# A two-layer graph convolution: the first layer's ReLU, second weight product and fp16 split move into the aggregation rounds

**Profiler page.** The page is one execution under the profiler, slowest core; times in us unless marked ns, Lnnn a source line. Parts: engine busy times, 40 slices in busy tenths (PEclk is TensorE's granted clock), DMA queues, the critical chain, the costliest instruction groups (busy, mean ns, idle before and its releaser), DMA issues.

```text
span 3021.4 us, 68918 instructions
## 1 busy us (share of the span) xinstructions
PE 2683.3 (89%) x21976; PEld 2167.9 (72%) x21977; DVE 1692.2 (56%) x3617; ACT 932.5 (31%) x1818; POOL 271.6 (9%) x218
## 2 busy tenths in 40 slices
PE   3873999999999999998599999995599999999998
PEld 2761777777777777776498888885477777777776
DVE  9996788787877878774423323334133333333333
ACT  1333444444444444446411111111122222222221
POOL 0000000000000000000002012203111211211212
PEclk9995999999999999999799999997799999999999
DMA  3000221121211212121266566656221221221121
GB/s 116 0 1 7 74 74 72 70 76 70 76 70 71 75 70 76 70 76 41 56 175 186 161 204 185 184 159 246 71 32 32 32 32 31 33 32 31 33 32 25
DMA packets 163865, 238.37 MB, mean 79 GB/s; under 512 B 19867, under 2 KB 159420, under 8 KB 163056
## 3 DMA queue, kind: packets, MB, share of 16 engines
q1 hardware_dynamic: 136026, 203.50, 21.2%
q0 software_dynamic: 20736, 27.32, 5.1%
q10 hardware_dynamic: 7020, 6.40, 0.6%
HBM read 124.74 MB, written 113.06 MB: 79 GB/s over the span
## 4 chain that ended last, share of the span: by engine, by line
PE 68%; DVE 15%; issue 12%; DVEq 2%; ACT 1%; DMA 1%; POOL 1%; ACTq 0%; POOLq 0%; SPq 0%
PE ps L971 26%; PE ps L1123 16%; PE ps L1140 9%; PE ps L942 3%; PE ps L954 3%; PE ps L1132 2%; DVE late L1473 2%; PE ps L932 2%; DVE late L1385 2%; DVE hid L1379 2%; DVE late L1396 2%; DVE late L1414 2%; DVE w L1309 1%; PE ps L926 1%; PE ps L884 1%
## 5 line engine op out<-in xcount | busy, mean ns | idle before, releaser
L971 PE MATMUL ps<-w 128*128 128x256 f16 x9604 | 1147.6, 277 | 32.4 <-DVE tick L1637 32.0
L971 PEld LDWEIGHTS ps<-w 128*128 128x128 f16 x9604 | 937.0, 100 | 154.4 <-issue 32.9
L1123 PE MATMUL ps<-w,tiles 128*128 x1696 | 507.0, 451 | 2.9 <-DVE hid L1810 2.3
L1473 DVE TENSOR_TENSOR late<-late,w 128x1792 bf16<-128x1792 bf16 (+1 forms) x392 | 381.3, 985 | 129.7 <-PE ps L954 122.5
L1123 PEld LDWEIGHTS ps<-w,tiles 128*128 128x128 f32 x1696 | 321.7, 190 | 155.9 <-issue 4.9
L746 ACT CAST w<-ps 128x896 f16<-128x896 f32 x343 | 310.7, 906 | 153.7 <-PE ps L954 143.7
L714 ACT ACTIVATE tiles<-ps 128x392 bf16<-128x392 f32 x294 | 186.0, 632 | 453.1 <-PE ps L932 452.9
L1140 PE MATMUL ps<-late,hid 114*128 x1272 | 298.1, 384 | 3.5 <-DVE tiles L1838 3.5
L632 POOL DMA_INDIRECT expert_lists<-late,pos_i x98 | 98.5, 1005 | 2015.0 <-DVE pos_i L1754 1987.3
L1810 DVE TENSOR_TENSOR hid<-hid,ps 128x684 f32<-128x684 f32 x106 | 91.9, 867 | 329.6 <-PE ps L1132 294.3
L1140 PEld LDWEIGHTS ps<-late,hid 114*128 114x128 f32 x1272 | 234.1, 191 | 34.3 <-issue 4.1
(11 more groups left out here) (230 smaller groups left out, 2616.2 us busy)
## 6 DMA issues: line engine op xcount, KB each, us to landing
cells<-w SPq DMA_DIRECT2D x343, 224.0 KB, 1.9
w<-cells SPq DMA_DIRECT2D x343, 224.0 KB, 3.1
tiles<-expert_lists SPq DMA_DIRECT2D x106, 130.0 KB, 2.0
w<-in_w SPq DMA_DIRECT2D x3, 2736.0 KB
acc<-in_x SPq DMA_DIRECT2D x1, 6144.0 KB
late<-in_x SPq DMA_DIRECT2D x48, 128.0 KB, 2.0
out_rows<-acc ACTq DMA_DIRECT2D x48, 128.0 KB
late<-in_w SPq DMA_DIRECT2D x24, 114.0 KB
```

The costliest lines, as they stand in the source:

```text
L971: mm = nc.tensor.matmul(psSum[dr], cells[q][:, c], parts[:, part, q * CELLS + c], start=q == 0 and c == 0 and part == 0, stop=q == BATCHES ...
L1123: mm = nc.tensor.matmul(ps[:, 2 * a + c, 0:HH], xT[:, r, k], w13[:, a, k, bass.ds(e * HP + c * HH, HH)], start=k == 0, stop=k == KC - 1)
L1473: ins = v.tensor_tensor(cell_hot[u % 2][a][:, 0:cells_of // 2], at.unsqueeze(2).to_broadcast([P, cells_of // 2, P, 2]), pair_numbers.unsqu ...
```

**Timings so far.**

| quantity | us |
|---|---|
| median of 3 runs | 3021.55 |
| lowest to highest | 3019.38 to 3022.79 |
| the profiled execution | 3023.53 |
| its span in the trace | 3021.4 |
| TensorE busy with matmuls | 2683.3 (89%) |
| VectorE busy | 1692.2 (56%) |
| ScalarE busy | 932.5 (31%) |

**Reference program.**

```python
def conv(z, W, b):
    h = z @ W
    msg = h[src] * norm[:, None]          # norm = dis[src] * dis[dst], dis = rsqrt(degree)
    return segment_sum(msg, dst) + b
z = relu(conv(layernorm(x), W1, b1))
z = conv(z, W2, b2)
x = x + z / max(norm(z), 1e-12)
...
t = layernorm(x)
gates = top-2 of softmax(t @ router_w.T), renormalized
out = x + sum_e gates_e * ((silu(t @ w1_e.T) * (t @ w3_e.T)) @ w2_e.T)
```

**Modification.** In the round of block d, layer 1 now also finishes block d - 1: ScalarE scales the sums (`scale_agg`), TensorE transposes them (`turn_agg`), ScalarE adds the bias and applies ReLU (`cut_agg`), TensorE multiplies by W2 (`agg_times`), ScalarE writes the high half and a scaled f32 copy of the rows (`keep_product`), and VectorE writes the low half (`low2`). The halves of layer 2 (`parts2`) lie in the place of the rows in `acc`; the scaled copy goes to DRAM and is fetched back block by block in layer 2, whose rows are now made in a ring of 4 (`z_ring`). The scales of the fp16 halves come from bounds (the norms of W1, W2 and b1, the layer-norm's greatest row norm of 16) in place of the measured greatest row, for layer 2 with the greatest row norm of layer 1 in it. In the setup, the layer norm's scaling moves from VectorE to ScalarE (`normal`), 5 of the 101 degree counts come first, `dis` is transposed without a trip to DRAM, and the split of layer 1 is interleaved with the preparation of the first two blocks. In layer 2, `choose` is cut in two (`choose`, then `place` one block later) and the ranks come most of a block later on TensorE; w1 and the part of w3 that was loaded at the end load in pieces.

```diff
+        parts2 = acc.rearrange("p b d -> p (b d)").bitcast(F16).rearrange("p (b q d) -> p q b d", b=NBLK, q=PARTS)
...
+            def store_rest(b, r):
+                sp.wait_ge(rest_made, b + 1)
+                sp.dma_start(rest_rows(b), rest_now[r]).then_inc(rest_stored[r], 16)
...
+            def fetch_rest(d, r, first=False):
+                if not first:
+                    sp.wait_ge(sums_taken, d + (1 + NB))
+                sp.dma_start(rest_back_ring[:, r], rest_rows(d)).then_inc(rest_back[r], 16)
...
+                sp.dma_start(w13[:, 0, :, bass.ds(w1_piece * k, w1_piece)], w1_src[:, :, bass.ds(w1_piece * k, w1_piece)]).then_inc(w13_loaded, 16)
+                sp.dma_start(w13[:, 1, 0, bass.ds(first_piece * k, first_piece)], w3_src[:, 0, bass.ds(first_piece * k, first_piece)]).then_inc(w13_loaded, 16)
...
+            def product_of(r, n):
+                gate(act, z_times_w, n + 1)
+                nc.scalar.copy(acc_block(n), psM[r]).then_inc(product_out, 1)
+            def normal(r, n):
+                gate(act, z_turned, n + 1)
+                nc.scalar.activation(zs[:, r], acc_block(n), ACT.Identity, bias=mean[:, bass.ds(n, 1)], scale=rstd[:, bass.ds(n, 1)]).then_inc(z_scaled, 1)
...
+                for b in range(first, first + count):
+                    nc.scalar.activation(parts[:, 0, b], acc[:, b], ACT.Copy, scale=row_scale[:, b:b + 1]).then_inc(high_made, 1)
...
+            def scale_agg(b):
+                gate(act, sums_taken, b + 3)
+                gate(act, agg_turned, b + 1)
+                nc.scalar.activation(z_now, acc_block(b), ACT.Copy, scale=dis_unscaled[:, bass.ds(b, 1)]).then_inc(agg_scaled, 1)
+            def cut_agg(b, r):
+                gate(act, agg_turned, b + 2)
+                gate(act, agg_times_w, b + 1)
+                for k in range(KC):
+                    ins = nc.scalar.activation(zT_now[:, k], psT_now[r][:, k], ACT.Relu, bias=b1col[:, k:k + 1])
+                ins.then_inc(agg_cut, 1)
+            def keep_product(b, r, stores):
+                gate(act, agg_times_w, b + 2)
+                gate(act, rest_scaled, b + 1)
+                gate(act, rest_stored[r], stores * 16 + 16)
+                nc.scalar.activation(rest_now[r], psM_now[r], ACT.Copy, scale=rest_scale[:, bass.ds(b, 1)]).then_inc(rest_made, 1)
+                nc.scalar.activation(half2(0, b), psM_now[r], ACT.Copy, scale=scale2[:, bass.ds(b, 1)]).then_inc(high2_made, 1)
...
+                    if q == 0 and not first:
+                        scale_agg(d - 1)
+                    if q == 1 and not first:
+                        cut_agg(d - 1, 1 - dr)
+                    if q == 3 and not first:
+                        keep_product(d - 1, 1 - dr, stores)
+                    if q == 3 and slots_of_next:
...
-                    act.wait_ge(scale_made, layer + 1)
-                    with act.Fori(0, NBLK // UN, 1) as i:
-                        for q in range(UN):
-                            b = UN * i + q
-                            nc.scalar.activation(parts[:, 0, bass.ds(b, 1), :].rearrange("p a d -> p (a d)"), acc_block(b), ACT.Copy,
-                                                 scale=row_scale[:, bass.ds(b, 1)]).then_inc(high_made, 1)
...
+            def aggregate(q, n, d, dr, layer=0):
+                if layer == 0:
+                    pe.wait_ge(cells_ready, n + 3)
+                else:
+                    pe.wait_ge(cells_back[q], 16 * d + 16)
+                if q == 0:
+                    pe.wait_ge(sums_taken, d + (NB * layer + 1))
...
+            def turn_agg(b, r):
+                pe.wait_ge(agg_scaled, b + 1)
+                for k in range(KC):
+                    mm = nc.tensor.transpose(psT_now[r][:, k], z_now[:, k * P:(k + 1) * P], ident[:])
+                mm.then_inc(agg_turned, 1)
+            def agg_times(b, r):
+                pe.wait_ge(agg_cut, b + 1)
+                pe.wait_ge(parts2_made, b + 1)
+                for k in range(KC):
+                    mm = nc.tensor.matmul(psM_now[r], zT_now[:, k], gw[:, 1, k], start=k == 0, stop=k == KC - 1)
+                mm.then_inc(agg_times_w, 1)
...
+            def rounds(d, dr, bucket=True, slots_of_next=True, first=False, last=False):
+                for q in range(BATCHES):
...
+                        pe.wait_ge(parts_made, (q + 1) * CELLS)
+                    aggregate(q, BATCHES * d + q, d, dr)
+                    if q == 0 and not first:
+                        turn_agg(d - 1, 1 - dr)
...
             for d in range(NB):
                 for q in range(BATCHES):
-                    aggregate(q, BATCHES * d + q, d, d % 2)
+                    if d == 0:
+                        pe.wait_ge(parts2_made, 2 + max((q + 1) * CELLS, NB - 1))
+                    aggregate(q, BATCHES * d + q, d, (d + 1) % 2, layer=1)
                     if d >= 3 and q == 3:
                         turn_t(d - 3)
+                    if q == 3 and d - 2 in POSTS:
+                        ranks(POSTS[d - 2])
                 if d >= 3:
                     route(d - 3)
-                if d - 1 in POSTS and d > 1:
-                    ranks(POSTS[d - 1])
...
-                def scale(r, n):
-                    gate(dve, z_turned, n + (NBLK * layer + 1))
-                    if layer == 1:
-                        v.tensor_scalar(zs[:, r], acc_block(n), dis_unscaled[:, bass.ds(n, 1)], None, ALU.mult).then_inc(z_scaled, 1)
...
+            then(v.tensor_scalar(limits[:, 0:1], norms_of_w[:, 0:1], LN_NORM, 1e-18, ALU.mult, ALU.max))
+            then(v.tensor_scalar(limits[:, 0:1], limits[:, 0:1], 1.0 / TOP, None, ALU.mult))
+            v.reciprocal(limits[:, 1:2], limits[:, 0:1])
...
+            v.tensor_scalar(dis_unscaled[:], dis[:], limits[:, 0:1], None, ALU.mult)
+            v.tensor_scalar(row_scale, dis[:], limits[:, 1:2], None, ALU.mult).then_inc(scale_made, 1)
...
+            def scale_rest(d):
+                one = bass.ds(d, 1)
+                v.scalar_tensor_tensor(rest_scale[:, one], loops[:, one], 1.0, scale2[:, one], ALU.add, ALU.mult).then_inc(rest_scaled, 1)
+            def low2(b, r):
+                gate(dve, high2_made, b + 1)
+                v.scalar_tensor_tensor(half2(1, b), psM_now[r], scale2[:, bass.ds(b, 1)], half2(0, b), ALU.mult, ALU.subtract).then_inc(parts2_made, 1)
+            def lows(first, count):
+                for b in range(first, first + count):
+                    dve.wait_ge(high_made, b + 1)
+                    v.scalar_tensor_tensor(parts[:, 1, b], acc[:, b], row_scale[:, b:b + 1], parts[:, 0, b], ALU.mult, ALU.subtract).then_inc(parts_made, 1)
...
+            def block_hots(d, dr, bucket=True, slots_of_next=True, first=False, last=False):
+                cell_hots(d, dr, 1, 1)
+                if not first:
+                    take_sums(d - 1, 1 - dr)
+                    scale_rest(d - 1)
...
             def take_sums_late(b):
                 dve.wait_ge(cells_used, BATCHES * (b + 2) + NB * BATCHES)
-                v.scalar_tensor_tensor(acc[:, b], acc[:, b], column(scaled_loops, b), psSum[b % 2], ALU.mult, ALU.add).then_inc(sums_taken, 1)
+                dve.wait_ge(rest_back[b % 2], 16 * (b // 2 + 1))
+                if b >= ZR:
+                    dve.wait_ge(out_stored[b % ZR], 16 * (b // ZR))
+                v.tensor_tensor(z_row(b), rest_back_ring[:, b % 2], psSum[(b + 1) % 2], ALU.add).then_inc(sums_taken, 1)
...
+            def place(g):
...
+                if b - 1 in POSTS:
+                    place(POSTS[b - 1])
                 if b in POSTS:
                     choose(POSTS[b])
```

More of the change, by code:

```diff
@@ L65 @@
 CB = 2
-assert COUNTS * CT == TILES and COUNTS >= CB * (NBLK - 2)
+EARLY = COUNTS - CB * (NBLK - 2)
+assert COUNTS * CT == TILES and EARLY > 0
 CODE = 64
@@ L544, in _ @@
             for r in range(2):
+                sp.wait_ge(rest_stored[r], 16 * (rests(r) + 1))
+            for r in range(2):
+                fetch_rest(r, r, first=True)
                 fetch_x(r, r, first=True)
             fetch_block(1)
+            w1_src = w1.rearrange("(k p) n -> p k n", p=P)
             w3_src = w3.rearrange("(k p) n -> p k n", p=P)
@@ L611, in _ @@
             left_regs = [pool.alloc_register(f"pool_left{q}") for q in range(2)]
-            for layer in range(2):
-                pool.wait_ge(cells_used, BATCHES + NB * BATCHES)
-                with if_left(pool, left_regs):
+            with if_left(pool, left_regs):
+                for layer in range(2):
                     for r in range(2):
@@ L677, in squares @@
[L677 to L690, removed]
@@ new lines, in in_turn @@
+            def in_turn(i, last=False):
+                for r in range(2):
+                    if not (last and r == 1):
+                        normal(1 - r, 2 * i + (r + 3))
+                    turned(r, 2 * i + (r + 2))
+                    product_of(r, 2 * i + r)
+                    squares(r, 2 * i + r)
```

(233 more changed lines are left out.)

990 lines of the change are left out of this document (427 added, 563 removed).

**Effect.** New time over old: 1.0246, so slower.

The changed kernel takes 3096.68 us (median of 4 runs, 3090.22 to 3097.95) against 3021.2 us before: 1.0246 times as long, 95% interval 1.0228 to 1.0263. 2908 us, with a range of 2860 to 2960, was forecast.

The account below looks back on a forecast made before the run. TensorE was taken to bound layer 1's rounds and layer 2, with a block-by-block chain bounding the gap between; 3021.5 - 101 + 58 - 35 - 16 - 18 gave about 2910 us, predicted as 2908 us, between 2860 and 2960.

Parts of the forecast that it names:

- I take 1.2 us per round, 58 us back.: Layer 1's rounds: work moved in from the gap, with new ScalarE handoffs, costs 1.2 us per round, 58 us in all.
- The 1.3 us of matmul time per block: Layer 1's rounds: TensorE gets 0.44 + 0.88 us more per block, 64 us over 48 rounds.
- The slower way: Layer 1's rounds: TensorE-ScalarE handoffs, twice per round in fixed order, stretch each by 4 us, about 3044 us; chance 0.05.
- The gap of 110 us between the layers goes, 101 us.: Between layer 1's last TensorE product and layer 2's first: 110 us shrink to one block's tail, about 9 us, saving 101.
- In the setup 16 us from VectorE's counting loop and 18 us from the split.: Setup: VectorE loses scaling of about 0.36 us per block, saving 16 us; the split overlaps the preparation, saving about 18.
- Five stops at the choices of experts go, 35 us.: Layer 2: ranks asked most of a block later remove five TensorE stops and slow stretches, about 7 us each, 35 us.
- The clock of 0.95: Layer 2: TensorE's clock after its 5.73 us idle in a 74 us window with a choice of experts.
- The added loads hide, and the end stays.: Layer 2's added loads hide beside a DMA share of 0.62; the end before the experts stays as it was.

**Why the prediction was wrong.**

**The main cause.** The kernel became slower since TensorE's order of instructions had the two transposes of the block before right behind the first of the seven batches of products of a round, while the sums they need were taken by VectorE 3.9 us after they were ready, behind other tiles in VectorE's own order: in one round of the trace the block's last products ended at 1063.0 us, the first batch of the next block at 1064.9 us, and the sums were taken from 1066.8 us. In every round TensorE stood about 3.5 us ahead of the transposes, at a granted clock that then fell (0.69 over the 5.5 us behind one such stop), and everything later in its round, and with it VectorE's one-hot tiles, came later. A round of layer 1 went from 21.82 to 26.13 us, 207 us over layer 1.

This was shown from both sides. With the transposes alone moved one batch later the kernel took 2974.9 us, and with the sums alone taken five instructions earlier on VectorE 2981.1 us, in place of 3096.7 us; either takes the stop away (the second all but 0.2 us a round) and leaves the rest of the order as it was. With the transposes moved one batch earlier the stop grew to 5.0 us and the kernel took 3217.7 us. The same work is done in all of them, so the added work by itself does not make the kernel slower, and the kernel before, at 3021 us, is beaten by either small reordering.

**"I take 1.2 us per round, 58 us back."** This term, what the moved work would cost in the rounds of layer 1, is the step that failed, by 149 us of a miss of 189: the rounds took 207 us more. The 1.3 us of matmul time per block that it started from were near. With the stop away and the clock at 0.99 TensorE is busy 21.70 us of a round, 1.2 us over the 20.51 us before. But the term priced work against the idle share of the round and gave the new handoffs nothing. Of the 4.3 us per round, 1.2 us is work, about 0.9 us the same work on the slower clock (22.61 us busy against 21.70), and 2.2 us idle time (3.52 us against 1.31). Without the stop 1.9 us stay, so the forecast of 1.2 us would have been short by 0.7 us even then: the idle time of the rounds did not take up the new work. With the transposes one batch later TensorE's waits have a new one of 0.7 us a round, for the marks that VectorE writes, and it is of the size of that rest.

**The slower way: new handoffs between TensorE and ScalarE that stretch each round by 4 us, with a chance of 0.05.** A round grew by 4.3 us. The way was named and priced, and its chance was the fault. It was right in part on the place: of the two handoffs per round only the first, ahead of the transposes, stopped TensorE, and the time lay in VectorE's sums in front of ScalarE's step, which the prediction did not name. The rows that could have raised the chance were in the trace of the kernel before. Its chain runs on VectorE from 1332.1 to 1342.8 us, nearly half a round, and the sums are taken in that stretch at 1341.45 us, 3.4 us after the block's last products ended:

```profile
1336.37 1.69 PE L971 MATMUL ps<-w 128*128 128x256 f16 x14
...
1341.45 0.47 DVE L1484 SCALAR_TENSOR_TENSOR acc<-acc,late,ps 128x256 f32<-128x256 f32 x1
```

**The gap of 110 us between the layers goes, 101 us.** Right: 11.1 us are left, and 99.5 us went.

**In the setup 16 us from VectorE's counting loop and 18 us from the split.** Right in kind and too high: the first product of layer 1 starts 26.1 us sooner. VectorE's last tile for the counts starts 13.1 us sooner (207.6 in place of 220.7 us), and the stretch from there to the first product is 13.0 us shorter.

**Five stops at the choices of experts go, 35 us.** Wrong: layer 2 became 12.3 us shorter. The ranks no longer end the stops, but the stops stayed, TensorE being idle for 4.2 to 5.5 us in the windows that hold one of the five: 1.7 us of each for rows that VectorE makes late at the choice, and the rest for the cells' loads, since the queue that asks for them stood behind the wait for x to be used. With the first four batches of cells asked ahead of x the kernel took 3070.5 us, 26.2 us less than the changed one, and layer 2 was 33.5 us shorter than in the kernel before. So the stops were worth about what was forecast, but the change alone did not remove them. The clock of 0.95 that the prediction took for the stretch behind a stop is the mean of a window of 74 us with the stop in it. The prediction looked at the engine that ended the wait before and not at the next one behind it.

**The added loads hide, and the end stays.** Nearly: layer 2 is not slower beside them (DMA share 0.69 against 0.61 before), the stretch to the first product of the experts takes 1.9 us more and the experts 3.6 us.

**A false lead.** The longest new wait in the table was VectorE's, 4.9 us a round ahead of the low half. Taking it away by moving the low half later made the kernel 32 us slower; VectorE then waited for TensorE at the values and the one-hot tiles. With TensorE's stop gone, the place of the low half changed nothing (2976.4 against 2974.9 us), though VectorE waited there for 4.3 us as before.

**The clock.** In the changed kernel's trace 14 products took 2.70 us behind a stop of 3.3 us and 1.69 us elsewhere, and the granted clock over the rounds was 0.94 and 0.88 in the kernels with the stop, 0.97 to 0.99 in those without it. The Trainium skill, in TensorE: Matmul & The Clock Gate, Part 1, says that TensorE's clock has two levels, 1.2 and 2.4 GHz, and that a lack of activity puts it to the lower one. The trace agrees: its clock stood at 0.50 behind the stop and at 1.00 later in the round.

**What to carry to other kernels.**

When work moves from a phase of its own into a tight round, price the places where it waits before you price its busy time: for each new handoff, find where the producer's own order reaches it, and put the consumer at least that far back in its order, or the producer's step ahead of work that can wait. Of several new waits here only the one on TensorE, which is busy for most of the round, cost time; an experiment that moves a wait in either direction, and its neighbours not at all, tells it from those that only fill slack. A stop whose releaser is taken away may have another releaser standing close behind, so look at what the queue does in that stretch.

**What the runs showed of the hardware.**

With a stop of some 3.5 us in every round of 26.13 us the granted clock of TensorE was 0.94 over the rounds, and about 0.9 us of slower work per round, an estimate from the busy times, came on top of the idle time. With a stop of 5.0 us the clock was 0.88. It was 0.88 too with the low half later and a stop of 3.3 us, so the length of the stop alone does not give the clock; what else does was not tried.

Loads of x, the stored rows and weights mostly took 0.31 to 0.39 us to issue in layer 2, but some up to 1.7 us: the load of part of w3's first half took 1.49 us at one of the five choices of experts, while the median of its 23 issues is 0.35 us. What those few waited for was not tried.
